# Values products of attention issued for two steps at a time in a Macaron block

### What is the reference?

```python
x = x + 0.5 * ffn(layernorm(x))            # silu(x W1) * (x W3), Walsh-Hadamard, W2
x = x + attention(layernorm(x))
x = x + 0.5 * ffn(layernorm(x))

# attention: x is 2 x 1024 x 256, 16 heads of 16
scores = einsum('bsnh,btnh->bnst', k, q) / sqrt(16)
scores = triu(scores) + -10000.0 * tril(ones, k=-1)
attn = softmax(scores, axis=2)
out = einsum('bnkq,bknh->bqnh', attn, v)
return out @ Wo + bo
```

### What does the change do?

The values products are no longer issued behind the scores of every step. Behind the scores of every even step those of the two steps before it are issued one after the other; in the last unit the final two stand behind the first part of the next stage. The wait for `suf_done` moves from the scores of step 1 to the values at step 2.

```diff
             def first_scores(s):
-                if s == 1:
-                    pe.wait_ge(suf_done, KT)
                 for p in range(2):
                     scores(s, s, p, 0, 0)
-                if s > 0:
-                    values(s - 1, s - 1, 0, 0)
+                if s == 2:
+                    pe.wait_ge(suf_done, KT)
+                    values(0, 0, 0, 0)
+                    values(1, 1, 0, 0)
...
-                    was_here = t - 1 < NSTEP - AHEAD
-                    values(step - 1, (s - 1) % NSTEP, par if was_here else 1 - par, unit if was_here else unit + 1)
+                    if s % 2 == 0:
+                        for back in (2, 1):
+                            was_here = t - back < NSTEP - AHEAD
+                            values(step - back, (s - back) % NSTEP, par if was_here else 1 - par, unit if was_here else unit + 1)
                 if last:
...
                     up(NC * NH, 0, 0)
-                    values(UNITS * NSTEP - 1, NSTEP - 1, par, unit)
+                    for back in (2, 1):
+                        values(UNITS * NSTEP - back, NSTEP - back, par, unit)
                     ring_item(("ot", 1, 0, 0), 1, ring0 + pos, unit, par, unit)
```

### What did one profiled run look like?

The page is one execution under the profiler, slowest core; times in us unless marked ns, Lnnn a source line. Parts: engine busy times, 40 slices in busy tenths (PEclk is TensorE's granted clock), DMA queues, the critical chain, the costliest instruction groups (busy, mean ns, idle before and its releaser), DMA issues.

```text
span 635.0 us, 11592 instructions
## 1 busy us (share of the span) xinstructions
PE 592.1 (93%) x3862; PEld 403.0 (63%) x3862; DVE 402.7 (63%) x790; ACT 290.8 (46%) x436; POOL 161.9 (25%) x236
## 2 busy tenths in 40 slices
PE   0798999999989978999999999998998999999996
PEld 0487888888876634344444444343446989898885
DVE  6786644445467737888788888886853543645433
ACT  1542332323344465666666666765574232332321
POOL 4218000000064653242333333245431100100000
PEclk9998999999999988999999999998999999999999
DMA  9300000000068322212121112110000001000001
GB/s 311 124 2 1 1 1 0 0 0 0 1 158 229 96 68 77 68 35 77 30 70 50 52 50 68 33 51 1 2 1 2 1 1 34 1 33 0 33 1 35
DMA packets 25936, 28.49 MB, mean 45 GB/s; under 512 B 4144, under 2 KB 22576, under 8 KB 25904
## 3 DMA queue, kind: packets, MB, share of 16 engines
q1 hardware_dynamic: 25904, 28.08, 15.7%
HBM read 19.48 MB, written 8.39 MB: 44 GB/s over the span
## 4 chain that ended last, share of the span: by engine, by line
PE 85%; DVE 5%; POOL 3%; issue 2%; ACT 2%; DMA 1%; SPq 0%; DVEq 0%; ACTq 0%; POOLq 0%
PE bank L503 28%; PE pair L518 14%; PE bank L690 11%; PE pair L675 10%; PE bank L648 9%; PE pair L603 2%; PE pair L462 2%; PE bank L654 2%; DVE mp L1182 1%; PE pair L490 1%; DVE xn L1022 1%; PE bank L663 1%; POOL x L1356 1%; DMA w_raw<-in_w2t 1%; PE bank L615 1%
## 5 line engine op out<-in xcount | busy, mean ns | idle before, releaser
L1182 DVE TENSOR_REDUCE mp<-bank 128x1 f32<-128x512 f32 (+3 forms) x304 | 182.1, 655 | 51.6 <-PE bank L654 27.1
L503 PE MATMUL bank<-xt,w 128*128 (+1 forms) x768 | 189.3, 396 | 2.5 <-DVE xt L1030 2.5
L948 ACT ACTIVATE probs<-pair 128x1024 f32<-128x1024 f32 (+1 forms) x192 | 150.2, 812 | 77.9 <-PE pair L675 76.7
L503 PEld LDWEIGHTS bank<-xt,w 128*128 128x128 f32 x768 | 141.3, 190 | 30.8 <-DVE xt L1030 2.9
L518 PE MATMUL pair<-w,uh 128*128 128x256 f32 x512 | 103.7, 285 | 3.1 <-DVE ul L1091 1.7
L648 PE MATMUL bank<-ks,qs 96*128 96x512 bf16 (+3 forms) x384 | 100.1, 331 | 1.4 <-DMA ks<-parts 1.3
L675 PE MATMUL pair<-qs,ks 99*128 99x512 bf16 (+3 forms) x384 | 95.2, 334 | 2.8 <-issue 2.7
L1086 DVE TENSOR_TENSOR u<-u,bank 128x512 f32<-128x512 f32 x64 | 43.8, 684 | 84.9 <-PE bank L503 84.2
L518 PEld LDWEIGHTS pair<-w,uh 128*128 128x128 f32 x512 | 84.8, 193 | 6.6 <-DVE w L1096 2.2
L850 ACT CAST uh<-u 128x512 fp32r<-128x512 f32 x64 | 39.6, 619 | 106.1 <-DVE u L1086 104.0
L690 PE MATMUL bank<-probs,vg 128*32 128x512 f32 (+3 forms) x768 | 83.1, 505 | 0.6 <-ACT probs L948 0.4
(11 more groups left out here) (116 smaller groups left out, 505.5 us busy)
## 6 DMA issues: line engine op xcount, KB each, us to landing
parts<-stage SPq DMA_DIRECT2D x32, 192.0 KB, 2.8
qs<-parts SPq DMA_DIRECT2D x16, 192.0 KB, 2.9
qs<-parts SPq DMA_DIRECT2D x48, 64.0 KB, 2.6
ks<-parts SPq DMA_DIRECT2D x16, 192.0 KB, 3.0
ks<-parts SPq DMA_DIRECT2D x48, 64.0 KB, 2.6
x<-in_x SPq DMA_DIRECT2D x4, 512.0 KB, 9.3
out_tokens<-x SPq DMA_DIRECT2D x4, 512.0 KB, 2.9
w_raw<-in_w2t SPq DMA_DIRECT2D x1, 1024.0 KB, 6.2
```

Of the source, the lines that this page charges most:

```text
L503: last = nc.tensor.matmul(ps[hc % 2][:], w[:, wp, d, hc * P:(hc + 1) * P], xt[:, bass.ds(c, 1), xp, d, :].rearrange("p o t -> p (o t)"), s ...
L948: nc.scalar.activation(probs[:, s % RING, 2 * p:2 * p + 2, 0:CH - q0], ps_s[p][:, :, 0:CH - q0], ACT.Exp, scale=SCALE).then_inc(p_done, 1)
L1182: nc.vector.reduce_max(mp[:, at:at + heads], src[:, 0:heads * n].rearrange("p (h n) -> p h n", n=n), AX.X).then_inc(ring_free, 1)
```

### How fast was the old version?

| | us |
|---|---|
| median of 3 runs | 636.32 |
| lowest and highest | 636.21, 638.02 |
| profiled execution, own time | 636.86 |
| its span in the trace | 635.0 |
| PE busy | 592.1 (93%) |
| DVE busy | 402.7 (63%) |
| ACT busy | 290.8 (46%) |
| POOL busy | 161.9 (25%) |

### What was expected?

The prediction took TensorE to bound the kernel during attention, its columns unchanged. From 636.3 us it took off 9.7 for seams and added 4.5 for waits for free banks: about 631 us, range 625.5 to 637.5.

### Did it help?

Change in run time: +2.3%.

| | before | changed |
|---|---|---|
| median, us | 636.27 (4 runs) | 651.52 (4 runs) |
| lowest and highest | 636.08, 638.02 | 649.59, 655.30 |
| profiled execution, span | 636.86, 635.0 | 649.59, 647.7 |
| PE busy | 592.1 | 590.3 |
| DVE busy | 402.7 | 400.5 |

The ratio is 1.0233, with a 95% interval of 1.0201 to 1.0266: the change costs 15.2 us. No engine got more work.

What follows compares the result with a forecast made beforehand.

Steps and rivals of the forecast that it cites:

- loses about 0.23 us going into and out of a values block: TensorE at a full values block: 0.09 us lost going in, 0.14 us coming out; two back to back lose it once.
- the 9.7 forecast: Seam time saved in attention: 0.23 us for each of 42 pairs in 7 units, 9.7 us in all.
- the stop in the supply of products: At wide pairs TensorE fills no ring bank for about 2.7 us; VectorE then idles some 0.7 us, four pairs a unit.
- the 2.0 us of three full banks: At a values pair: the ring's three banks hold 3 x 0.655 = 2.0 us of VectorE's work.
- its slack is 15% of about 29 us, 4.4 us a unit: VectorE in a unit of attention: 4.4 us of slack, part of it already lost elsewhere.
- only 0.65 us a unit was counted as given back: TensorE's waits for free banks: 0.65 us a unit taken as given back, 4.5 us in all.
- The rival that was named: Reduction bursts overrun VectorE; TensorE waits 0.5 us at 28 wide pairs, 14 us against 9.7: 640.6 us; slower by over 0.3%: 0.16.
- The step that probabilities, masks and output copies are released early enough: Slots of these three in attention: claimed to be released early enough, with no cost put in the sum.
- The last unit was taken as neutral: Last unit of attention: no score reductions fill TensorE, ScalarE sets the pace, so nothing is won there.

### Why was the prediction wrong?

The forecast was 631 us, 5 us faster; measured were 651.5, 15.2 us slower (2.3%), and outside the range. The main cause is that VectorE had no slack to give. Grouping two values blocks stops its supply of products for longer; behind the pair it is the bottleneck for seven products or more, and TensorE waits for free banks. With VectorE's maxima cut to half their columns in both orders the change cost 2.4 us (632.8 against 630.4) instead of 15.2. With ScalarE's exponentials cut instead it cost 16.4 (652.6 against 636.2).

- That TensorE loses about 0.23 us going into and out of a values block, and that a pair pays it once, was right: 1.27 us a unit of 6 pairs, 0.21 us a pair. With the columns of maxima and exponentials both halved it was still 1.2 us. So the gain was there: 7 x 1.27 = 8.9 us, close to the 9.7 forecast, in a kernel that became slower.
- That the stop in the supply of products would leave VectorE idle in the four wide pairs of a unit was right in kind and too small at each. It was put at 0.7 us; the trace shows 2.11, 1.89, 1.19 and 1.17 us. At the pair at 353.05 the stop was sized well (2.7 us forecast, 2.6 from there to the next maximum at 355.66), but VectorE had 1.4 us of work left when it began (up to 354.46), not the 2.0 us of three full banks. All idle stretches over 0.2 us grew from 4.46 to 7.22 us a unit; these 2.76 us are close to four times 0.7, since the stretches of before went into them.
- The step that failed is the price of that: "its slack is 15% of about 29 us, 4.4 us a unit", of which so much was taken to absorb the new idle time that only 0.65 us a unit was counted as given back, a figure that no row gave. The 4.46 us of idle time were there, but they were stretches in which no product was ready, 0.2 to 1.0 us at a time. They could not be used to catch up, since nothing was ready then. VectorE's own work (30.36 - 4.46 = 25.9 us before, 32.67 - 7.22 = 25.5 changed) stayed nearly put, and the new idle time lengthened the unit: 2.76 us more idle, 2.3 us longer.
- The waits that this made on TensorE are 1.83 us a unit ahead of the products for VectorE and 0.80 ahead of the transposes of maxima and outputs, instead of 0.65 in all. The rival that was named (bursts overrun VectorE, TensorE waits 0.5 us at each wide pair, 640.6 us) had the right mechanism and three quarters of the size: 2.0 us a unit against 1.83 + 0.80.
- The step that probabilities, masks and output copies are released early enough missed a second cost. With no values between an odd step's scores and the next ones, scores lose 0.85 us a unit more. Alone it is not what made the kernel slow: with the exponentials halved the change cost 16.4 us. With the maxima halved it takes back what the seams save (1.29 us a unit lost ahead of scores, against 0.04 in the order of before).
- The last unit was taken as neutral, and isn't: from its start to the last matmul the trace has 3.3 us more, about 1 us of which is a values block that the new order moves there from the first unit; 4.57 instead of 0.37 us are lost ahead of scores. With maxima and exponentials both halved it is 1.5 us with that block, so about 0.5 without it.

What isn't settled: with maxima and exponentials both halved the orders are even (627.5 against 626.3, intervals overlapping), though the seams still save time. The trace shows a chain of six small VectorE operations ahead of a transpose (0.7 us a unit), the last unit, and one stretch more at the lower clock. That was read off, not tested alone. That the loss comes from the burst, and not from anything else that needs VectorE's full length, is read from the traces as well: no run put products for VectorE between the two blocks of a pair. Nor was a deeper ring of banks tried: the kernel's tensors fill the eight PSUM banks (three of the ring, one of outputs, four of scores).

The Trainium skill, "Perfetto Trace Analysis", Optimization Strategy, says that a gap repeating on the engine that should be saturated can mean too few SBUF or PSUM buffers. The trace has such gaps, 40 waits of products for maxima between 320 and 400 us where before there were 8; that a further bank would close them no run here shows.

### What carries over to other kernels?

A block of work on the bounding engine that feeds nobody also hides waits and spaces out the feeding of other engines. Before two are merged, compare the longest stretch without supply (here 2.6 us: 1.9 us of blocks plus what precedes the first new product) with the work that the buffers hold when it begins (here 1.4 us, not the 2.0 us of full ones). A neighbour that is 85% busy in small regular gaps may be full and not 15% free. Count the new gaps against its gaps of before in one period: here they grew by 2.76 us, and the period by 2.3.

### What did the runs show of the hardware?

- Half the columns cost more than half the time: the maxima fell from 653 to 406 ns on average, the exponentials from 814 to 507.
- TensorE's granted clock falls to its half level for short stretches in the middle of attention, in some executions more often than in others. In the traces each such stretch began at, or up to 2 us behind, the end of a pause of TensorE of 1.3 to 2.7 us. The rows below, of the kernel before, hold one: TensorE had been idle for 2.02 us, and the clock (the third number from the end) was 0.66 on average in the next 5 us, then 1.00, with TensorE busy in all of it. The same pause does not always bring the lower level: with the maxima halved, a pause of 2.37 us ahead of 432 us did in the order of before and did not in the changed order. The profiled executions were at 0.988 before and 0.994 changed, so the clock is not what made the change slow.

```profile
437.69 0.22 PE L658 MATMUL bank<-ident_b,mpart 128*48 128x128 bf16 x1 [2.02 <-POOL mpart L320]
core 0: us, PE busy (x) PEld busy (x) DVE busy (x) ACT busy (x) POOL busy (x), PEclk, DMA share, GB/s
438.00:443.00 5.00, 5.00 (x22) 1.44 (x21) 2.63 (x5) 1.91 (x2) 0.12 (x1) 0.66 0.01 2
443.00:448.00 5.00, 5.00 (x38) 2.00 (x37) 4.11 (x8) 3.22 (x5) 3.56 (x3) 1.00 0.01 3
```
